# Second feed-forward layer of a macaron block as a transposed float32r product of two parts

## The diff under test

The second layer is computed the other way round: the quantised weights are stationary, as float32r, and the hidden layer moves, 512 tokens at a time, so that features come to lie on partitions. For this `hidden` is taken apart in a float32r part and a float32r rest, a slice of 512 tokens by 128 features at a time, by GpSimd (by VectorE for two of the four slices in the very first and very last feed-forward). TensorE makes eight products in two pieces; ScalarE copies the result out of PSUM and adds half of b2, now a column; TensorE transposes the four blocks back in a third piece; VectorE adds that to the residual in place, and GpSimd's bias sums for the feed-forwards are gone. The places of pieces in the loop and the order of GpSimd's work are moved accordingly. Left out below: new semaphores, tiles that now share memory (the rotation writes over its swapped operand, raw weights lie in new tiles), and the one-column form of b2.

```diff
@@ -52,13 +53,12 @@
 SIDE = {
     0: ("ffn1_T", 0, "ffn1"), 1: ("ffn1_up", 0, "ffn1"), 2: ("ffn1_up", 1, "ffn1"),
     3: ("heads_T", 1, "post"), 4: ("ffn1_up", 2, "ffn1"), 5: ("max_T", 1, "core"),
-    6: ("out_T", 0, "post"), 7: ("ffn1_up", 3, "ffn1"), 8: ("out", 0, "post"),
-    9: ("ffn1_down", 0, "ffn1"), 10: ("ffn1_down", 1, "ffn1"), 11: ("ffn1_down", 2, "ffn1"), 12: ("ffn1_down", 3, "ffn1"),
-    13: ("max_T", 2, "core"), 14: ("v", 0, "values"),
-    16: ("ffn2_T", 0, "post"), 17: ("ffn2_up", 0, "post"), 18: ("ffn2_up", 1, "post"), 19: ("heads_T", 0, "core"),
-    20: ("ffn2_up", 2, "post"), 21: ("max_T", 3, "core"), 22: ("ffn2_up", 3, "post"),
-    23: ("ffn2_down", 0, "post"), 24: ("ffn2_down", 1, "post"), 25: ("ffn2_down", 2, "post"), 26: ("ffn2_down", 3, "post"),
-    27: ("attn_T", 0, "ffn1"), 28: ("k", 0, "ffn1"), 29: ("max_T", 4, "core"), 30: ("q", 0, "ffn1"),
+    6: ("out_T", 0, "post"), 7: ("ffn1_up", 3, "ffn1"), 8: ("out", 0, "post"), 10: ("v", 0, "values"),
+    13: ("max_T", 2, "core"), 14: ("ffn1_down", 0, "ffn1"), 15: ("ffn1_down", 1, "ffn1"), 16: ("ffn1_back", 0, "ffn1"),
+    17: ("ffn2_T", 0, "post"), 18: ("ffn2_up", 0, "post"), 19: ("heads_T", 0, "core"), 20: ("ffn2_up", 1, "post"),
+    21: ("max_T", 3, "core"), 22: ("ffn2_up", 2, "post"), 23: ("ffn2_up", 3, "post"),
+    24: ("attn_T", 0, "ffn1"), 25: ("k", 0, "ffn1"), 26: ("ffn2_down", 0, "post"), 27: ("ffn2_down", 1, "post"),
+    28: ("ffn2_back", 0, "post"), 29: ("max_T", 4, "core"), 30: ("q", 0, "ffn1"),
 }
 
 
@@ -66,7 +66,7 @@
               4: ("ffn1_up", 0, 2, 0), 6: ("ffn1_up", 1, 2, 0), 7: ("ffn1_up", 2, 2, 0), 8: ("ffn1_up", 3, 2, 0)}
 
 
-STATS = {4: ("ffn1", 3), 9: ("ffn2", -1), 13: ("attn", 2)}
+STATS = {4: ("ffn1", 3), 9: ("ffn2", -1), 17: ("attn", 2)}
 
 
 def on(kind, b):
@@ -96,7 +96,7 @@
 
 def ffn_uses(n, j, banks):
     return ([(f"{n}_T", 0, j, banks[0])] + [(f"{n}_up", f, j, banks[(1 + f) % 3]) for f in range(FT)]
-            + [(f"{n}_down", t, j, banks[(1 + FT) % 3]) for t in range(T)])
+            + [(f"{n}_down", half, j, banks[(1 + FT) % 3]) for half in range(2)] + [(f"{n}_back", 0, j, banks[0])])
 
 
 PROLOGUE = (ffn_uses("ffn1", 0, (0, 1, 2)) + [("attn_T", 0, 0, 0), ("k", 0, 0, 1), ("q", 0, 0, 2), ("v", 0, 0, 0)]
...
@@ -154,15 +154,19 @@
         k_stack = sb("k_stack", [P, 2, NPAIR, S], F32R)
         v_heads = sb("v_heads", [P, 2, T * NPAIR, WIN])
         hidden = sb("hidden", [P, FT, S])
-        w1_raw = sb("w1_raw", [P, F])
-        w2_raw = sb("w2_raw", [P, FT, D])
+        hidden_hi = sb("hidden_hi", [P, FT, S], F32R)
+        hidden_lo = sb("hidden_lo", [P, FT, S], F32R)
+        y_T = sb("y_T", [P, S])
+        attn_T = sb("attn_T", [P, S])
+        w1_raw, w2_raw = y_T, attn_T
         w1_q = sb("w1_q", [P, F], F16)
-        w2_q = sb("w2_q", [P, FT, D])
+        w2_q = sb("w2_q", [P, FT, D], F32R)
...
@@ -292,8 +300,21 @@
                 return s_hid[name[:4]], index * FT + (arg + 1)
             if name in ("ffn1_T", "ffn2_T"):
                 return s_lo[name[:4]], index + 1
+            if name in ("ffn1_down", "ffn2_down"):
+                return s_yT[name[:4]], index + 1
             return {"attn_T": s_xT, "v": s_v, "out_T": s_outT, "out": s_x2,
-                    "ffn1_down": s_x1, "ffn2_down": s_y}[name], index + 1
+                    "ffn1_back": s_x1, "ffn2_back": s_y}[name], index + 1
+
+        def parts_by_vector(n, j):
+
+            return (1, 3) if (n, j) in (("ffn1", 0), ("ffn2", B - 1)) else ()
+
+        def parts_done(n, j):
+
+            mine = len(parts_by_vector(n, j))
+            before = len(parts_by_vector(n, 0)) if j else 0
+            counts = [(s_parts[n], (j + 1) * FT - before - mine)]
+            return counts + [(s_parts_d[n], mine)] if mine else counts
 
         def stacked(j, g):
 
@@ -303,6 +324,13 @@
 
         def batch_rows(j):
             return resid[:, j * T:(j + 1) * T, :]
+
+        def take_apart(engine, n, j, f, hi_done, hi_count, done):
+
+            engine.wait_ge(s_hid[n], j * FT + f + 1)
+            engine.tensor_scalar(hidden_hi[:, f, :], hidden[:, f, :], 1.0, 0.0, ALU.mult, ALU.add).then_inc(hi_done, 1)
+            engine.wait_ge(hi_done, hi_count)
+            engine.tensor_tensor(hidden_lo[:, f, :], hidden[:, f, :], hidden_hi[:, f, :].bitcast(F32), ALU.subtract).then_inc(done, 1)
 
         def rotate_begin(engine, n, j):
             done = j * ROPE_STEPS
@@ -313,9 +341,9 @@
         def rotate_end(engine, n, j):
             done = j * ROPE_STEPS
             engine.wait_ge(s_swap[n], (j + 1) * 32)
-            engine.tensor_tensor(rope_b[n][:], qk_swap[n][:], sin_t[:], ALU.mult).then_inc(s_rope[n], 1)
+            engine.tensor_tensor(qk_swap[n][:], qk_swap[n][:], sin_t[:], ALU.mult).then_inc(s_rope[n], 1)
             engine.wait_ge(s_rope[n], done + 2)
-            engine.tensor_tensor(rope_a[n][:], rope_a[n][:], rope_b[n][:], ALU.add).then_inc(s_rope[n], 1)
+            engine.tensor_tensor(rope_a[n][:], rope_a[n][:], qk_swap[n][:], ALU.add).then_inc(s_rope[n], 1)
             engine.wait_ge(s_rope[n], done + 3)
             wait(engine, s_scratch[n], j * 16 * PARTS)
             engine.tensor_scalar(qk_parts[n][:, 0, :], rope_a[n][:], 1.0, 0.0, ALU.mult, ALU.add).then_inc(s_rope[n], 1)
...
@@ -393,15 +421,15 @@
                 if b < B:
                     max_row(b * NQ + 2)
                     max_row(b * NQ + 3)
-                if b > 0:
-                    sp.wait_ge(s_y, b)
-                    sp.dma_start(out[b - 1].rearrange("(p t) d -> p t d", t=T), batch_rows(b - 1)).then_inc(s_stored, 16)
                 if on("ffn1", b):
                     swap("k", b + 2)
                 if on("values", b):
                     max_row((b + 1) * NQ)
                 if on("ffn1", b):
                     swap("q", b + 2)
+                if b > 0:
+                    sp.wait_ge(s_y, b)
+                    sp.dma_start(out[b - 1].rearrange("(p t) d -> p t d", t=T), batch_rows(b - 1)).then_inc(s_stored, 16)
             sp.wait_ge(s_stored, 16 * B)
 
         @block.tensor
...
@@ -500,12 +528,19 @@
                     mm.then_inc(s_up[which], 1)
                 elif name.endswith("_down"):
                     if arg == 0:
-                        pe.wait_ge(s_hid[which], (index + 1) * FT)
-                    for n in range(FT):
-                        mm = pe.matmul(to[:, arg * P:(arg + 1) * P], hidden[:, n, arg * P:(arg + 1) * P],
-                                       w2_q[:, n, :], start=(n == 0), stop=(n == FT - 1))
-                    if arg == T - 1:
+                        for done in parts_done(which, index):
+                            pe.wait_ge(*done)
+                    for f in (2 * arg, 2 * arg + 1):
+                        for part in (hidden_hi, hidden_lo):
+                            mm = pe.matmul(to, w2_q[:, f, :], part[:, f, :], start=(f == 0 and part is hidden_hi),
+                                           stop=(f == FT - 1 and part is hidden_lo))
+                    if arg == 1:
                         mm.then_inc(s_down[which], 1)
+                elif name.endswith("_back"):
+                    pe.wait_ge(s_yT[which], index + 1)
+                    for t in range(T):
+                        mm = pe.transpose(to[:, t * P:(t + 1) * P], y_T[:, t * P:(t + 1) * P], ident_f[:])
+                    mm.then_inc(s_back[which], 1)
 
             def fill(count):
                 some = ones_f[:].bitcast(BF16)
@@ -579,6 +614,10 @@
                 elif name.endswith("_up"):
                     act.wait_ge(s_up[which], index * FT + (arg + 1))
                     act.activation(hidden[:, arg, :], of, ACT.Relu, bias=b1_col[:, arg:arg + 1]).then_inc(s_hid[which], 1)
+                elif name.endswith("_down") and arg == 1:
+                    act.wait_ge(s_down[which], index + 1)
+                    wait(act, s_b2h, 1 if (which, index) == ("ffn1", 0) else 0)
+                    act.activation(y_T[:], of, ACT.Identity, bias=b2_half[:]).then_inc(s_yT[which], 1)
                 elif name == "out_T":
                     act.wait_ge(s_outT_psum, index + 1)
                     act.activation(attn_T[:], of, ACT.Copy).then_inc(s_outT, 1)
...
@@ -671,12 +710,14 @@
                                       bv_rows[:].rearrange("p t (h k c) -> p (t h) k c", k=2, c=DH), ALU.add).then_inc(s_v, 1)
                 elif name == "out":
                     dve.wait_ge(s_out_psum, index + 1)
-                    dve.wait_ge(s_xb["out"], index + 1)
-                    dve.tensor_tensor(batch_rows(index), tokens_of(b), xb["out"][:], ALU.add).then_inc(s_x2, 1)
-                elif name.endswith("_down") and arg == T - 1:
-                    dve.wait_ge(s_down[which], index + 1)
-                    dve.wait_ge(s_xb[which], index + 1)
-                    dve.tensor_tensor(batch_rows(index), tokens_of(b), xb[which][:], ALU.add)\
+                    dve.wait_ge(s_xb, index + 1)
```

(92 more changed lines are left out.)

## What the kernel has to compute

```python
def _L0_ffn_ref(x, W1, b1, W2, b2):
    Wq1 = _quantize(W1)          # clip(round(W / (mean|W| + 1e-5)), -1, 1)
    Wq2 = _quantize(W2)
    h = jax.nn.relu(jnp.einsum('bsd,fd->bsf', x, Wq1) + b1)   # 128 -> 512
    out = jnp.einsum('bsf,df->bsd', h, Wq2) + b2              # 512 -> 128
    return out

x = x + 0.5 * _L0_ffn_ref(_layernorm(x), W1, b1, W2, b2)
x = x + _L0_attn_ref(_layernorm(x), Wq, bq, Wk, bk, Wv, bv, Wo, bo)
x = x + 0.5 * _L0_ffn_ref(_layernorm(x), W1, b1, W2, b2)
```

## Where the time went without the edit

| | before |
|---|---|
| time, median of 3 runs | 601.58 us (601.21 to 603.02) |
| profiled execution, its own time | 601.21 us |
| its span in the profile | 599.4 us |
| TensorE (PE) busy | 530.5 us, 88% |
| VectorE (DVE) busy | 387.4 us, 65% |
| ScalarE (ACT) busy | 334.8 us, 56% |
| GpSimd (POOL) busy | 238.1 us, 40% |
| granted clock of TensorE, mean | 0.96 |

### One profiled run, no edit

How to read it: one execution, slowest core, us unless ns; L and a number is a source line. 1 busy time by engine, 2 the same in 40 slices (tenths; PEclk the granted TensorE clock), 3 DMA queues, 4 the chain that set the end, 5 groups by cost and what they waited for, 6 DMA issues and landing times.

```text
span 599.4 us, 8750 instructions
## 1 busy us (share of the span) xinstructions
PE 530.5 (88%) x3270; PEld 240.3 (40%) x3270; DVE 387.4 (65%) x547; ACT 334.8 (56%) x421; POOL 238.1 (40%) x313
## 2 busy tenths in 40 slices
PE   3749979889999999999999999999998989898876
PEld 2535424333534344434534353434443334332444
DVE  1434756867785777677866778577767866787010
ACT  1211056667565766577566657576657656666632
POOL 5174362527442545445542734264515421112111
PEclk7888689999999999999999899999999989999998
DMA  4528037102800353032601271036203530000000
GB/s 97 167 53 255 9 106 193 21 19 89 212 4 19 107 150 64 2 90 107 141 2 38 88 194 20 20 106 164 51 2 111 146 81 2 20 2 2 7 14 17
DMA packets 19200, 44.87 MB, mean 75 GB/s; under 512 B 2646, under 2 KB 5206, under 8 KB 18134
## 3 DMA queue, kind: packets, MB, share of 16 engines
q1 hardware_dynamic: 18320, 43.53, 26.4%
q10 hardware_dynamic: 838, 0.79, 0.7%
HBM read 20.45 MB, written 18.87 MB: 66 GB/s over the span
## 4 chain that ended last, share of the span: by engine, by line
PE 59%; ACT 17%; issue 10%; DVE 7%; POOL 2%; ACTq 2%; DMA 2%; SPq 0%; POOLq 0%
PE heads_acc L452 20%; PE unit L437 11%; ACT probs L591 11%; PE side L505 7%; PE unit L422 6%; ACT hidden L581 4%; PE side L488 2%; PE side L499 2%; PE heads_acc L513 2%; DVE maxima L648 2%; DVE resid L679 2%; ACTq L605 2%; DVE x_lo L665 2%; PE side L474 1%; PE side L493 1%
## 5 line engine op out<-in xcount | busy, mean ns | idle before, releaser
L648 DVE TENSOR_REDUCE maxima<-unit 128x2 f32<-128x1024 f32 x256 | 311.8, 1223 | 130.6 <-PE unit L422 130.4
L591 ACT ACTIVATE probs<-unit 128x1024 f32<-128x1024 f32 x256 | 259.9, 1024 | 163.9 <-PE unit L437 163.8
L452 PE MATMUL heads_acc<-probs,v_heads 128*32 128x512 f32 x1024 | 139.0, 615 | 1.0 <-ACT probs L591 1.0
L437 PE MATMUL unit<-q_stack,k_stack 35*128 35x512 f32 x512 | 127.1, 494 | 1.0 <-DMA q_stack<-max_T 1.0
L422 PE MATMUL unit<-k_stack,q_stack 33*128 33x512 f32 x512 | 112.1, 434 | 14.5 <-ACT probs L591 13.4
L437 PEld LDWEIGHTS unit<-q_stack,k_stack 35*128 35x128 f32 x512 | 47.9, 184 | 145.4 <-issue 75.1
L765 POOL TENSOR_SCALAR max_parts<-maxima 128x16 fp32r<-128x16 f32 x32 | 6.5, 205 | 185.8 <-DVE maxima L648 185.8
L505 PE MATMUL side<-w_q,hidden 128*128 128x128 f32 x448 | 63.8, 286 | 2.9 <-ACT hidden L581 2.0
L422 PEld LDWEIGHTS unit<-k_stack,q_stack 33*128 33x128 f32 x512 | 49.3, 189 | 39.1 <-ACT probs L591 34.5
L505 PEld LDWEIGHTS side<-w_q,hidden 128*128 128x128 f32 x448 | 54.0, 191 | 21.9 <-issue 14.1
L748 POOL TENSOR_SCALAR normed_ffn<-resid,mean_var_ffn,rstd_ffn 128x128 f32<-128x128 f32 x64 | 50.3, 800 | 1.0
(11 more groups left out here) (102 smaller groups left out, 419.3 us busy)
## 6 DMA issues: line engine op xcount, KB each, us to landing
k_scratch<-k_parts SPq DMA_DIRECT2D x16, 512.0 KB, 2.8
q_scratch<-q_parts SPq DMA_DIRECT2D x16, 512.0 KB, 3.6
k_stack<-k_scratch SPq DMA_DIRECT2D x14, 512.0 KB, 7.3
q_stack<-q_scratch SPq DMA_DIRECT2D x14, 512.0 KB, 9.2
resid<-in_x SPq DMA_DIRECT2D x8, 256.0 KB, 5.3
k_swap<-k SPq DMA_DIRECT2D x16, 128.0 KB, 2.3
q_swap<-q SPq DMA_DIRECT2D x16, 128.0 KB, 2.3
out_y<-resid SPq DMA_DIRECT2D x8, 256.0 KB, 2.1
```

What stands on the lines that cost most here:

```text
L437: mm = pe.matmul(to[:, e, :], k_stack[part, quad // NQ % 2, pair, kt * P:(kt + 1) * P], q_stack[part, quad // NQ % 2, pair, :], start=True ...
L452: mm = pe.matmul(heads_acc[32 * j:32 * j + 32, :], v_heads[:, b % 2, at, ODD * odd:ODD * odd + 32], probs[:, burst % RING, j, :], start=(k ...
L591: act.activation(probs[:, burst % RING, 2 * pp:2 * pp + 2, :], unit_of(exp_use(n)), ACT.Exp, scale=SCALE).then_inc(s_exp, 1)
L648: dve.tensor_reduce(maxima[:, quad % 2, :, r], unit_of(max_use(k)), AX_X, ALU.max).then_inc(s_max, 1)
```

## On the chip

The kernel now needs 5.4% more time.

The changed kernel took 638.65 us (median of 12 runs, 628.93 to 653.4) against 601.83 us (median of 12 runs of the kernel before beside it). The ratio is 1.054, 95% interval 1.048 to 1.060; all ratios here are taken from the faster of two groups into which the runs of a kernel fall, while the median of all runs is 36.8 us higher. The forecast was 597 us, range 586 to 609.

What follows compares the result with a forecast made beforehand. The prediction took TensorE to set the pace in the loop, with hardly an idle moment. From 601.6 us it took 13.8 saved in the loop and added 10 at the edges: about 597 us, range 586 to 609.

Steps and rivals of the forecast that it cites:

- That a microsecond taken from TensorE in the loop is gained: Loop: TensorE sets the pace, so each microsecond taken from it is gained if ScalarE's exponentials and VectorE's maxima keep up.
- Float32r products of 0.33 us each: New second layer: a full product costs about as much as two score products, 0.33 us, so eight cost 2.64 us.
- The strongest rival: Loop: a full product takes about 0.44 us, saving only 0.2 us each time; kernel ends at 609 us; no separate chance.
- ScalarE's added copy: Loop: ScalarE's added eviction of about 0.61 us should hide behind the scores.
- 13.8 us gained in the loop: Loop: each feed-forward saves about 1.06 us of TensorE time, and the 13 of them 13.8 us.
- 10 us lost at the ends: Edges, nothing hides: about 2 us more in first and last feed-forward each, about 6 us in the second.
- GpSimd's parts fit into its idle time: Loop: GpSimd's parts, 0.66 + 1.28 us a slice, fit into its idle time.

## Looking back

### Why the prediction was wrong

The forecast was 597 us, a gain of 13.8 us in the loop against 10 us lost at the two ends (601.6 - 13.8 + 10 is 597.8); the change made the kernel 36.8 us slower. **The main cause is TensorE's clock, which new idle moments let fall to half.** In the loop of each sequence GpSimd splits the maxima of the fourth quad behind the layer norm for the attention, and the change moved the statistics of that norm from step 13 to step 17. TensorE then idled 1.0 us for the split in each of sequences 1 to 5, and 1.3 us in sequence 0. In the profiled run its granted clock went from 2.4 to 1.2 GHz right behind three of these six waits, for 23.9 us in sequence 1 and again in sequence 2, and for 13.7 us in sequence 0.

With that split put ahead of the layer norm in GpSimd's order, and nothing else, the kernel took 618.2 instead of 638.7 us, and the ratio to the kernel before fell from 1.054 to 1.025 (1.016 to 1.033). With GpSimd left late but TensorE kept at work by twelve small products it took 618.9 us, ratio 1.028 (1.022 to 1.034). With the split put ahead and longer runs of filling products in the waits ahead of and behind the loop, 605.0 us remained, against 603.5 us for the kernel before on the same chip: no gain, and no loss that the runs can tell (0.999 to 1.009). So the half clock in the loop cost some 20 us (15 to 17 by the ratios), and keeping TensorE at work at the ends gave back some 13 us.

Point by point:

- *That a microsecond taken from TensorE in the loop is gained.* This is the step that failed. Its condition named ScalarE and VectorE, and neither GpSimd nor TensorE's own clock. The profile of the kernel before shows a granted clock of 0.80 to 0.86 in the first 100 us, where TensorE waits for up to 8.9 us at a time, and later in the loop two falls of 3.4 us at waits of 0.8 us. The question not asked was whether the moved work would make TensorE wait. The diff shows the order, and the lengths could be had from the trace of before. In sequence 1 TensorE came from the transposes of step 17 to that of the maxima in 7.6 us; from the same start VectorE's statistics were done after 3.2 us, with a row of maxima and another subtraction ahead of them, the layer norm took another 4.7, and the split 0.5 or so. With the statistics moved to step 18 and nothing else, the old kernel took 639.7 us.
- *Float32r products of 0.33 us each.* The size was off to the good side: 2.24 us for eight. With the transposes TensorE saves 1.5 us for each feed-forward, not 1.06. The strongest rival, a product of 0.44 us at full clock, is ruled out. ScalarE's added copy took 0.69 us, not 0.61.
- *13.8 us gained in the loop.* With the split ahead of the layer norm, sequences 1 to 5 lasted 316.8 us in all against 322.7 us before, both with 3.4 us of half clock: 6 us for ten feed-forwards, where 10.6 were forecast and TensorE was spared 15. A part went into waiting (in sequence 5 the waits of TensorE longer than 0.1 us came to 3.3 us, against 2.4); where the rest went was not found. With the twelve small products the whole loop gained 3.5 us (495.9 against 499.4 us, with 13.7 us of half clock in each).
- *10 us lost at the ends.* They cost 14.5 us ahead of the loop and 6.1 us behind it. With TensorE kept at work there by fillers, the first, the second and the last feed-forward took 10.2, 12.9 and 10.2 us from the first product to the add into the residual, against 7.3, 8.3 and 7.1 us in the kernel before, in part at half clock: 10.7 us more in all, where the forecast had 2, 6 and 2. The sum was sized well, though in the first and the last it was VectorE's two slices (4.5 and 4.6 us) that ended last and not GpSimd's. What was left out is the clock, as in the loop.
- *GpSimd's parts fit into its idle time.* Their sizes held (0.63 and 1.28 us a slice). But what counted was the order on GpSimd, not its busy share, which was 52%: a short job that TensorE needed stood behind a longer one that had come late.

The Trainium skill, in "TensorE: Matmul & The Clock Gate", section "HAM oscillation — how this bites in real kernels", describes a related pattern: work that pauses for an unhidden wait starts its next stretch at the slow clock, again and again. This case agrees in that values products took 1.94 us behind such a wait and 1.07 us otherwise. It differs in size: there the wait is longer than the work between two waits, here a wait of 1.0 us in a loop that is otherwise almost full was enough in two of five sequences.

Two things stay open. Sequences 3, 4 and 5 had the same 1.0 us wait for GpSimd in the profiled run, and the clock did not fall there; what tells them apart was not found. And with the split ahead of the layer norm, waits of 1.0 us at another place left the clock alone in all of five sequences. The waits nearby may count as well (0.5 us some nine microseconds ahead of the falls in sequences 1 and 2), but the same 0.5 us stood ahead of the wait in sequence 3, and no run varied it.

### What to carry to other kernels

When a change takes work off TensorE, ask first where TensorE will newly wait, and price each such wait by the clock and not by its length alone: here six waits of 1.0 to 1.3 us, one in each of six sequences, stood for 15 to 20 us of the time. Follow every engine's fixed order for a short result that TensorE needs (a split, a scale) and put it ahead of longer work whose input comes later. Where a wait can't be avoided, small products that write to a bank about to be overwritten can keep the clock; twelve of them in each sequence, 1.48 us long, gave back the same 15 to 20 us.

### What the runs showed of the hardware

- The half clock outlasted its cause: in the changed kernel TensorE was busy without a gap from 204 to 224 us, and the granted clock stayed at 0.50. The length of the wait did not tell the length of the fall: behind the same wait of 3.9 us early in the loop it lasted 6.8 us in the kernel before, 10.2 us in the changed one and 75 us in the run with all fillers.
- Float32r products over all 128 rows and 512 columns follow each other in 0.23 us at full clock and in 0.43 us at half clock.
- VectorE's conversion of one slice took 0.43 us in the first feed-forward, where it began 0.09 us ahead of the end of GpSimd's conversion, and 1.45 us in the last, where it began 0.10 us behind the start of GpSimd's subtraction of 1.26 us. The Trainium skill, "SBUF — State Buffer", section "Terms", says that VectorE and GpSimd share one pair of ports, which one instruction holds to its end. The lengths fit that; no run here took the two apart.
